# Probability transposes woven between matmuls in a two-layer graph attention kernel

## The edit

The four transposes of group 0 are issued singly between the matmuls of score bank 2 (behind the first, second, fourth and fifth of six), those of group 1 in the same way in score bank 3, those of group 2 behind the four high-part matmuls of value group 0, and those of group 3 in value group 1. The waits that a group of transposes needs are now taken ahead of the bank or value group that holds it; for groups 2 and 3 the wait for a free PSUM bank is dropped, as the value group's own wait covers it. The transposes of groups 0 and 1 of a layer's last tile stay in groups. Number and kind of the instructions are the same.

```diff
--- before.py
+++ after.py
@@ -724,36 +724,49 @@
                                               start=False, stop=(k == K - 1))
                     mm.then_inc(y_ready, 1)
 
-            def score(l, t, b, c):
+            def score(l, t, b, c, between=None):
                 for k in range(K):
                     cols = slice(c * BANK, (c + 1) * BANK)
                     nc.tensor.matmul(scores[:, c, :], yT_hi[:, b, k, :], keys_hi[:, k, cols],
                                      start=(k == 0), stop=False)
+                    if between is not None:
+                        between(2 * k)
                     nc.tensor.matmul(scores[:, c, :], yT_hi[:, b, k, :], keys_lo[:, k, cols],
                                      start=False, stop=False)
+                    if between is not None:
+                        between(2 * k + 1)
                     mm = nc.tensor.matmul(scores[:, c, :], yT_lo[:, b, k, :], keys_hi[:, k, cols],
                                           start=False, stop=(k == K - 1))
                 mm.then_inc(scores_ready, 1)
 
-            def transpose_probs(l, t, b, q):
+            def may_transpose(l, t, q, bank_free=False):
+
                 g = l * T + t
                 pe.wait_ge(masked, C * g + q + 1)
-                bank = BANK_OF_GROUP[q]
                 if isinstance(t, int) and t == 0:
                     pe.wait_ge(y_stored, K * (l + 1) * C)
                     pe.wait_ge(m_split, 2)
+                if bank_free:
+                    return
                 if q >= TP_BANKS:
                     pe.wait_ge(probsT_split, Q * g + q - TP_BANKS + 1)
                 elif not (isinstance(t, int) and g == 0):
-
-                    held = max(r for r in range(Q) if BANK_OF_GROUP[r] == bank)
+                    held = max(r for r in range(Q) if BANK_OF_GROUP[r] == BANK_OF_GROUP[q])
                     pe.wait_ge(probsT_split, Q * (g - 1) + held + 1)
+
+            def transpose_block(b, q, j):
+
+                lhs = probs[:, b, (q * JB + j) * P:(q * JB + j + 1) * P]
+                mm = nc.tensor.transpose(tp[:, BANK_OF_GROUP[q], j * P:(j + 1) * P], lhs, ident[:])
+                if j == JB - 1:
+                    mm.then_inc(probsT_ready, 1)
+
+            def transpose_probs(l, t, b, q):
+                may_transpose(l, t, q)
                 for j in range(JB):
-                    lhs = probs[:, b, (q * JB + j) * P:(q * JB + j + 1) * P]
-                    mm = nc.tensor.transpose(tp[:, bank, j * P:(j + 1) * P], lhs, ident[:])
-                mm.then_inc(probsT_ready, 1)
-
-            def weigh(l, t, q):
+                    transpose_block(b, q, j)
+
+            def weigh(l, t, q, between=None):
 
 
                 g = l * T + t
@@ -773,10 +786,14 @@
                         nc.tensor.matmul(bank[:, 0:D], hi, wh[:, rows, 0:D], start=first, stop=False)
                         nc.tensor.matmul(bank[:, 0:D], hi, wh[:, rows, D:2 * D], start=False, stop=False)
                         mm = nc.tensor.matmul(bank[:, 0:D], lo, wh[:, rows, 0:D], start=False, stop=final)
+                        if between is not None:
+                            between(j)
                         continue
                     if final:
                         with_lo()
                     mm = nc.tensor.matmul(bank, hi, wh[:, rows, :], start=first, stop=final)
+                    if between is not None:
+                        between(j)
                     if not final:
                         with_lo()
                 if q == Q - 1:
@@ -787,20 +804,22 @@
                 g = l * T + s
                 pe.wait_ge(yT_split, g + 1)
                 for c in range(C):
-                    if c == C - 1:
-                        transpose_probs(l, s - 1, 1 - b, 0)
-                        transpose_probs(l, s - 1, 1 - b, 1)
                     pe.wait_ge(probs_ready, C * (g - 1) + c + 1)
-                    score(l, s, b, c)
+                    if c >= C - 2:
+                        q = c - (C - 2)
+                        may_transpose(l, s - 1, q)
+                        score(l, s, b, c, lambda j: transpose_block(1 - b, q, j))
+                    else:
+                        score(l, s, b, c)
                 value_rest(l, s - 1, 1 - b, s)
 
             def value_rest(l, t, b, s):
 
 
-                transpose_probs(l, t, b, 2)
-                weigh(l, t, 0)
-                transpose_probs(l, t, b, 3)
-                weigh(l, t, 1)
+                may_transpose(l, t, 2, bank_free=True)
+                weigh(l, t, 0, lambda j: transpose_block(b, 2, j))
+                may_transpose(l, t, 3, bank_free=True)
+                weigh(l, t, 1, lambda j: transpose_block(b, 3, j))
                 weigh(l, t, 2)
                 if isinstance(s, int) and s == T - 1:
                     transpose_probs(l, T - 1, 1, 0)
```

## What the kernel has to compute

```python
def _gat_layer(x, W, adj):            # x 2048x256, adj 2048x2048, W 256x512, all fp32
    proj = x @ W
    Wh, Ws = jnp.split(proj, 2, axis=-1)
    scores = Wh @ Ws.T
    a = jax.nn.softmax(scores, axis=-1) * adj
    out = a @ Wh
    out = out + x
    return jax.nn.leaky_relu(out, 0.01)

y = x
for l in range(2):
    y = _gat_layer(y, W_stack[l], adj)
return _layernorm(x + y, axis=-1)     # eps 1e-5
```

## The kernel as it stood

| | before |
|---|---|
| median of 3 runs | 485.5 us (485.39 to 485.56) |
| span of the profiled execution | 483.9 us |
| mean granted TensorE clock | 0.997 |
| TensorE matmul busy | 473.5 us, 98% |
| TensorE weight load busy | 412.2 us, 85% |
| VectorE busy | 372.7 us, 77% |
| ScalarE busy | 206.9 us, 43% |
| TensorE's share of the chain that ended last | 95% |

### One profiled run, no edit

The page is one execution under the profiler, slowest core; times in us unless marked ns, Lnnn a source line. Parts: engine busy times, 40 slices in busy tenths (PEclk is TensorE's granted clock), DMA queues, the critical chain, the costliest instruction groups (busy, mean ns, idle before and its releaser), DMA issues.

```text
span 483.9 us, 8427 instructions
## 1 busy us (share of the span) xinstructions
PE 473.5 (98%) x2740; PEld 412.2 (85%) x2740; DVE 372.7 (77%) x779; ACT 206.9 (43%) x517; POOL 58.6 (12%) x117
## 2 busy tenths in 40 slices
PE   7999999999999999999999999999999999999995
PEld 6988888888888888888999888888888888888884
DVE  4868777777777877777688687878888888888784
ACT  5822444444333444443666244333344443444451
POOL 1300000000000000000022001111111111111103
PEclk9999999999999999999999999999999999999998
DMA  8302021222222222222200022222222222222100
GB/s 290 145 1 81 16 87 78 87 87 87 87 87 87 87 87 87 87 88 87 86 4 1 1 87 89 98 98 98 87 98 98 98 98 98 98 80 72 56 12 33
DMA packets 9586, 39.03 MB, mean 81 GB/s; under 512 B 864, under 2 KB 4960, under 8 KB 5472
## 3 DMA queue, kind: packets, MB, share of 16 engines
q1 hardware_dynamic: 9568, 38.80, 22.4%
HBM read 36.70 MB, written 2.10 MB: 80 GB/s over the span
## 4 chain that ended last, share of the span: by engine, by line
PE 95%; DMA 2%; DVE 1%; issue 0%; SPq 0%; ACT 0%; POOLq 0%; DVEq 0%; POOL 0%
PE pv L779 23%; PE scores L734 12%; PE scores L730 12%; PE scores L732 12%; PE pv L770 12%; PE tp L753 12%; DMA x_all<-in_x_dram 2%; PE tp L668 1%; PE scores L705 1%; PE scores L707 1%; PE scores L706 1%; PE tp L721 1%; PE tp L722 1%; PE tp L723 1%; PE scores L773 1%; PE scores L775 1%
## 5 line engine op out<-in xcount | busy, mean ns | idle before, releaser
L779 PE MATMUL pv<-wh,probsT_hi 128*128 128x512 f32 x480 | 177.8, 407 | 0.0
L336 ACT CAST probsT_hi<-tp 128x512 fp32r<-128x512 f32 x128 | 72.0, 588 | 199.9 <-PE tp L753 199.9
L770 PE MATMUL pv<-wh,probsT_lo 128*128 128x256 f32 x480 | 129.9, 281 | 0.0
L487 DVE TENSOR_TENSOR probsT_lo<-tp,probsT_hi 128x512 fp32r<-128x512 f32 x128 | 85.5, 689 | 43.6 <-ACT probsT_hi L336 43.1
L779 PEld LDWEIGHTS pv<-wh,probsT_hi 128*128 128x128 f32 x480 | 90.2, 188 | 17.2
L730 PE MATMUL scores<-keys_hi,yT_hi 128*128 128x512 f32 x256 | 102.5, 400 | 0.0
L464 DVE TENSOR_REDUCE bank_max<-scores 128x1 f32<-128x512 f32 x128 | 85.5, 687 | 21.4 <-PE scores L734 21.4
L734 PE MATMUL scores<-keys_hi,yT_lo 128*128 128x512 f32 x256 | 100.2, 391 | 0.0
L732 PE MATMUL scores<-keys_lo,yT_hi 128*128 128x512 f32 x256 | 99.8, 390 | 0.0
L342 ACT ACTIVATE probs<-scores,neg_max 128x512 f32<-128x512 f32 x128 | 86.5, 696 | 22.7 <-DVE neg_max L469 22.7
L770 PEld LDWEIGHTS pv<-wh,probsT_lo 128*128 128x128 f32 x480 | 91.0, 190 | 1.2
(11 more groups left out here) (87 smaller groups left out, 418.1 us busy)
## 6 DMA issues: line engine op xcount, KB each, us to landing
adj_sb<-in_adj_dram SPq DMA_DIRECT2D x32, 1024.0 KB, 4.8
out_dram<-normed SPq DMA_DIRECT2D x16, 128.0 KB, 1.7
x_all<-in_x_dram SPq DMA_DIRECT2D x1, 1408.0 KB, 9.0
w_raw<-in_L_gnn_W_stack_dram SPq DMA_DIRECT2D x2, 512.0 KB, 6.8
x_all<-in_x_dram SPq DMA_DIRECT2D x1, 384.0 KB, 4.4
x_all<-in_x_dram SPq DMA_DIRECT2D x2, 128.0 KB, 2.1
```

Source lines behind the costliest of these rows:

```text
L336: nc.scalar.copy(probsT_hi[:, q, :], tp[:, BANK_OF_GROUP[q], :]).then_inc(probsT_hi_ready, 1)
L487: nc.vector.tensor_tensor(probsT_lo[:, q, :], tp[:, BANK_OF_GROUP[q], :], probsT_hi[:, q, :].bitcast(F32), ALU.subtract).then_inc(probsT_s ...
L770: nc.tensor.matmul(bank[:, 0:D], lo, wh[:, rows, 0:D], start=False, stop=False)
L779: mm = nc.tensor.matmul(bank, hi, wh[:, rows, :], start=first, stop=final)
```

## Timing with the edit

Slower: a run takes 2.3% more time than it did.

The kernel after took 496.5 us (median of 4 runs, 496.45 to 496.94) against 485.5 us before: a ratio of 1.0229, 95% interval 1.0215 to 1.0244. It is 2.3% slower, 11.0 us, and outside the range of the prediction.

What follows compares the result with a forecast made beforehand. The prediction took TensorE to bound the kernel (busy for 98% of the span). To 485.5 us it added 3 to 5 us of stalls and no saving, and forecast 488.5 us, range 483.0 to 496.0.

Steps and rivals of the forecast that it cites:

- The price of a transpose: On TensorE: 0.11 us per transpose, woven as in a group, so 1.75 us of a 12.85 us step stays.
- The late low part inside the steps: At value group 3's weight load: TensorE stalls 0.1 to 0.15 us a step, 3 to 5 us over 32 tiles.
- The slip of the exponentials and masks: The final maximum and exponentials slip by about 1 us, absorbed by VectorE's pauses of 0.4 to 0.7 us each.
- The way to a faster kernel: 13 more long-matmul boundaries a step save 0.01 us each, 4 us; with low part just in time 481.5 us; faster 0.20.

## Afterwards

### Why the prediction was wrong

The main cause of the 11 us is where the transposes of the last probability group (group 3) stand, not that they stand alone. Before, they were in one block ahead of value group 1; woven, the last of them comes with the last block of that group, about 1.3 us later. With only this group woven the kernel took 494.5 us, and with this group alone put back into a block 487.2 us, on a chip where the kernel before took 485.9. The loss has two parts of about the same size: a wait in every step, which the prediction had, and waits at the two layers' ends, which it put at nothing.

**The price of a transpose: held within 0.01 us, and nothing was saved.** The prediction read 0.11 us per transpose from a block of eight and one of four, and expected the same woven. After, eight woven into value groups cost (3.68 - 8 x 0.353)/8 = 0.107 us each, with 0.353 us for a block of value matmuls without a transpose (as in the same groups before); in the score banks (3.68 - 12 x 0.2275)/8 = 0.119 against (3.62 - 12 x 0.2275)/8 = 0.111 before, with 0.2275 us for a score matmul. Over 28 steps the score banks cost 1.5 us more, and value groups 0 and 1 give back 0.4: 1.1 us that the sum did not have.

Why weaving hides nothing is a reading of the rows of weight loads, and no run tested it. One weight load goes ahead of each matmul and overlaps the matmul before it. Behind a 512-column matmul the transpose's own load is hidden, but then the load of the matmul after the transpose has only the short transpose to hide behind. Transposes in a block start 109 ns apart. The Trainium skill, "TensorE: Matmul & The Clock Gate", section "LDWEIGHTS (loading the stationary operand)", gives a load in ns as its columns divided by 1.2, so 107 ns for 128 columns, as an estimate; the trace agrees with the 109 ns. That the load sets this price, and not the transpose itself, stays open, as no run changed one without the other.

**The late low part inside the steps: held.** The prediction had the low part of group 3 ready 1.62 us after the last transpose started, and 0.1 to 0.15 us too late for value group 3's weights, 3 to 5 us over the kernel. Measured: 1.62 us, and TensorE's weight load waits up to 0.2 us for VectorE in a step, 4.4 us in 24 waits. With group 3's transposes still woven but the last of them 0.5 us earlier, this wait was gone (the low part ended 0.5 us ahead of the weight load) and the kernel took 489.7 us. The forecast of 488.5 us took the lower end of this term.

**The slip of the exponentials and masks: this step failed.** The prediction saw that the exponentials start about 1 us later and said that VectorE's pauses would absorb it, so the slip was no term of the sum. It cost about 4.6 us. ScalarE takes its work in order and has the rounding of group 3 ahead of the next tile's exponentials, so these start 1.3 us later, with VectorE's masks behind them. The masks start the full 1.3 us later too; VectorE's pauses take up part of the slip only behind them (the next tile's first maximum starts 3.2 us after the start of its step, 2.6 before). In the middle of a layer the slip costs nothing, as TensorE has two score banks (2.7 us) to compute before it needs the first mask, and that mask, which starts 11.6 us after the start of one step, is needed in score bank 2 of the next, 15.8 us after it. At the end of a layer there is no next tile to score: TensorE comes to the last tile's transposes right after value group 2 and finds the masks missing (0.91 us between starts, 0.12 before). Two more waits follow, for the low part of the last tile's group 0 (0.63 against 0.24) and for the first rows of the next layer (1.31 against 0.12). The low part is late through the masks and through the woven group 2 together: the starts there were 0.38 us apart with group 3 in a block, and 0.23 with only group 3 woven, as the block of group 2 then covered it. The two ends cost 2.8 and 2.3 us. With group 3 in a block in the last two tiles of each layer alone, and woven in all others, the kernel took 492.3 us, 6.4 more than the kernel before and not 11.0. What is left at the ends with group 3 in a block is 0.2 to 0.3 us each. The prediction read one steady step and multiplied it by 32 tiles; the last scoring step of each layer, two in thirty, and what follows it held nearly half the loss.

**What adds up.** From the traces, for a span that is 10.7 us longer: 4.4 us of waiting for group 3's low part in the steps, 1.1 us for the woven transposes, 5 us at the layers' ends, and 0.4 us in one early step of layer 0 (tile 2). In that step the weight load of value group 0 started at 64.68, just behind the low part of group 0, which VectorE ended at 64.61. The step took 13.45 us in the kernel after and 13.44 with group 3 in a block in the last two tiles alone, but 13.01 with only group 3 woven and 12.86 with group 3 in a block everywhere, so this loss needs both. By runs, group 3 alone brings 8.6 us and the other three groups 1.3; of the 1 us between their sum and 11, this step is 0.4, and the rest was not taken apart. The 1.3 us are not the woven transposes' price alone: 0.7 of them come in eight steps of layer 1, where the low part of the woven group 2 stands behind a normalisation and statistics on VectorE, and the weight load of value group 2 starts 0.05 us behind it.

**The way to a faster kernel** that the prediction allowed, 0.01 us saved at each boundary with a long matmul, is not there: with three of four groups woven and the late one in a block, the kernel is still 0.3% slower than before.

### What to carry to other kernels

Before moving work of the busiest engine, price it where it stands and where it goes: here a transpose costs about 0.11 us in either place, so weaving could gain nothing. Then follow the work's result through the other engines to its reader, and follow also what stands behind it in their queues; a slip that a steady step absorbs has to be checked again at the first and last steps of a loop, where the work that covered it is missing. If such work has to be woven, it belongs in the first slots and not evenly spread: with the last of the same four transposes 0.5 us earlier, the kernel lost 3.8 us where it had lost 11.

### What the runs showed of the hardware that was not expected

By the sums over whole stages, a transpose woven between two score matmuls cost 0.119 us, one between the matmuls of a value group 0.107 and one in a block 0.111. The weight-load rows of the kernel after do not single out the transpose:

```profile
152.72 0.19 PEld L734 LDWEIGHTS scores<-keys_lo,yT_hi 128*128 128x128 f32 x1
152.85 0.14 PEld L760 LDWEIGHTS tp<-ident,probs 128*128 128x128 f32 x1
...
156.39 0.19 PEld L783 LDWEIGHTS pv<-wh,probsT_lo 128*128 128x128 f32 x1
156.50 0.19 PEld L794 LDWEIGHTS pv<-wh,probsT_hi 128*128 128x128 f32 x1
156.64 0.14 PEld L760 LDWEIGHTS tp<-ident,probs 128*128 128x128 f32 x1
```

In the score bank the load of this transposed block starts 0.13 us behind the load before it, in the value group 0.14 (156.50 to 156.64). Part of the difference is the measure. Value blocks without a transpose take from 0.343 to 0.361 us, so that their mean depends on the stage: 0.353 in value groups 0 and 1 of the kernel before, 0.350 in groups 2 and 3. By the second, the price in the value groups is 0.110 us. What makes the rest of the difference, 0.01 us in the score banks, was not tried.
